# Per-token attention: the second product in fp32 on 32x32 tiles, and a new order for the start of the kernel

## What was changed

The second product takes the probabilities (transposed in 32x32 blocks) as fp32 weights and the fp32 value rows as the moving operand, for each group of four tokens as four matmuls on the four diagonal 32x32 tiles of TensorE. All bf16 splits of probabilities and values, the block-diagonal placing, GpSimd's memsets, the copies and transposes of the output and its folding go; VectorE transposes the result straight from PSUM. Scores move one gate/up group later. The q and k groups of one index now share a PSUM bank, and ScalarE rounds group u+1 ahead of the second part of group u. VectorE makes gated product 0 and 1 around the preparing of the down weights. At the start x is loaded first; the one-hot matrix is made from the indices already loaded and is transposed by TensorE; all three groups of scales are chosen inside the convolution, after its steps 1, 3 and 5; the nibbles of k-row 2 are unpacked earlier.

```diff
-    GROUP_AFTER = 2
+    GROUP_AFTER = (1, 3, 5)
@@ SyncE's loads; ScalarE's queue now loads sh, x's second tile and the table
-        sp.dma_start(sh[:], index_in).then_inc(index_loaded, 16)
         sp.dma_start(xin[0:P, 0, :], x[0:P, :]).then_inc(x_in[0], 16)
-        for r in range(KD):
-            sp.dma_start(tab[P // KD * r:P // KD * r + G_GU, :], gu_table[:, r % 2 * GU_COLS // 2:(r % 2 + 1) * GU_COLS // 2]).then_inc(tab_in, 16)
         sp.dma_start(idf[:], ident).then_inc(ident_in, 16)
+        t = NTC - 1
+        sp.dma_start(xin[0:tile_rows(t), t, :], x[t * P:t * P + tile_rows(t), :]).then_inc(x_in[t], 16)
...
@@ TensorE, start
-        pe.wait_ge(tab_in, 16 * KD)
-        pe.wait_ge(choice_chain, 4)
-        for n in range(2):
-            scales_chosen(n)
         pe.wait_ge(ident_in, 16)
-        pe.wait_ge(group_out, KD)
+        pe.wait_ge(choice_chain, 1)
+        pe.transpose(ps[:, XT, 0:P], near[:].rearrange("p r g -> p (r g)"), idf[:]).then_inc(choice_chain, 1)
+        pe.wait_ge(choice_chain, 3)
         transposes_in()
...
-                    if j * KD + k == GROUP_AFTER:
-                        pe.wait_ge(xT_act, KD // 2)
-                        pe.wait_ge(xT_dve, KD // 2)
-                        scales_chosen(2)
+                    if j * KD + k in GROUP_AFTER:
+                        scales_chosen(GROUP_AFTER.index(j * KD + k))
@@ layer 1, GpSimd
         for u in range(NQK):
             last_qk(u)
-            g = slice(u % NQ * (NG // NQ), (u % NQ + 1) * (NG // NQ))
-            pool.memset(vb[:, u // NQ, g].rearrange("p g n q w d -> p (g n q w d)").bitcast(U32), 0).then_inc(s_["zeroed1"], 1)
-        for c in range(NCH):
-            v_rest(c)
-            v_last(c)
@@ layer 1, ScalarE
+        qk_high(0)
         for u in range(NQK):
-            qk_parts(u)
-        v_first(0)
-        v_mid(0)
-        v_first(1)
-        gate_tanh(0)
-        v_mid(1)
+            if u + 1 < NQK:
+                qk_high(u + 1)
+            qk_mid(u)
@@ layer 1, VectorE
+        value_rows(1)
+        gated(0)
         d_prepared()
-        gated(0)
+        gated(1)
         d_summed()
...
         def fold(c):
-            dve.wait_ge(s_["otr_full"], c + 1)
...
+            dve.wait_ge(s_["av_done1"], c + 1)
+            dve.transpose(ct[:, c, :, :].rearrange("p d h -> p (d h)"), ps[:, OUT + c, :]).then_inc(s_["ct_ready"], 1)
@@ layer 1, TensorE
+            if t == NCH - 1 and u >= NQ:
+                pe.wait_ge(s_["r_ready"], u - NQ + 1)
...
         def weighted(c):
-            pe.wait_ge(s_["pl_ready"], c + 1)
...
-                for n in range(3):
-                    pe.matmul(out_g, v_hm, p3[n], start=(n == 0), stop=False, skip_group_check=True)
-                last = pe.matmul(out_g, v_l0, p3[0], start=False, stop=True, skip_group_check=True)
+            pe.wait_ge(s_["T_ready"], c + 1)
+            pe.wait_ge(s_["vT_ready"], NCH)
+            for g in range(NG):
+                for q in range(TPG):
+                    own = slice(32 * q, 32 * q + 32)
+                    last = pe.matmul(ps[own, OUT + c, :].rearrange("p (d g) -> p g d", g=NG)[:, g, :], T[own, c, g * H1:(g + 1) * H1],
+                                     vT[own, c, :].rearrange("p (d g) -> p g d", g=NG)[:, g, :], start=True, stop=True, skip_group_check=True)
```

More of the change, by code:

```diff
@@ L89 @@
 N_INDEX = KD + FT
-C_SHIFT, C_LOW, C_ONES, C_GROUP, C_WRAPPED, N_CONTROL = N_INDEX, N_INDEX + 1, N_INDEX + 2, N_INDEX + 3, N_INDEX + 4, N_INDEX + 5
+C_SHIFT, C_LOW, C_ONES, C_COUNT, N_CONTROL = N_INDEX, N_INDEX + 1, N_INDEX + 2, N_INDEX + 3, N_INDEX + 3 + G_GU
 B_CONV, B_Q, B_K, B_V, B_O, B_Q1, B_K1 = 0, 3, 11, 19, 27, 28, 32
@@ L151, in layer0 @@
 def layer0(nc, ctx, at, ps, x, w_conv_in, w_rest_in, bias_f, proj_b, base_b, ident, ident_bf, causal, iota8,
-           w1_in, gu_packed_in, gu_table, gu_zeros, index_rows, d_packed_in, d_table, index_in, keep):
+           w1_in, gu_packed_in, gu_table, gu_zeros, d_packed_in, d_table, index_in, keep):
     x1, idf, w_conv, xin, w1, gu, idx, w1_loaded, w, dpk, sh, bf = (keep[n] for n in "x1 idf w_conv xin w1 gu idx w1_loaded w_rest dpk sh bf".split())
@@ L164, in layer0 @@
     tab, = at.row(at.stage + 4 * (KD * LC + 3 * L + 2 * NPAIR * L), (("tab", [P, GU_COLS // 2], F32),))
-    ir, near, same, chosen = at.row(at.stage + 4 * (KD * LC + 3 * L + 2 * NPAIR * L + 3 * HG * P + 2 * HG * P + NPAIR * L), (
-        ("ir", [P, P], I32), ("near", [P, P], F32), ("same", [P, P], F32), ("chosen", [P, P], F32)))
+    near, chosen = at.row(at.stage + 4 * (KD * LC + 3 * L + 2 * NPAIR * L + 3 * HG * P + 2 * HG * P + NPAIR * L), (
+        ("near", [P, KD, P // KD], F32), ("chosen", [P, P], F32)))
     idb = sb("idb", [P, P], BF16)
@@ L200, in layer0 @@
     gu_in = [sem(f"gu_in{k}") for k in range(KD)]
-    rows_in, tab_in, choice_chain, group_full, group_out = (sem(n) for n in "rows_in tab_in choice_chain group_full group_out".split())
+    tab_in, choice_chain, group_full, group_out = (sem(n) for n in "tab_in choice_chain group_full group_out".split())
     zeroed, kh_zeroed, mhalf_set, brow_ready = sem("zeroed"), sem("kh_zeroed"), sem("mhalf_set"), sem("brow_ready")
@@ L284, in packed @@
             sp.dma_start(pk[:, k, :], gu_packed_in[:, k * GU_COLS // 4:(k + 1) * GU_COLS // 4]).then_inc(packed_in[k], 16)
-        sp.dma_start(sh[:], index_in).then_inc(index_loaded, 16)
         sp.dma_start(xin[0:P, 0, :], x[0:P, :]).then_inc(x_in[0], 16)
-        for r in range(KD):
-            sp.dma_start(tab[P // KD * r:P // KD * r + G_GU, :], gu_table[:, r % 2 * GU_COLS // 2:(r % 2 + 1) * GU_COLS // 2]).then_inc(tab_in, 16)
         sp.dma_start(idf[:], ident).then_inc(ident_in, 16)
-        sp.dma_start(w_conv[:, 0:CONV_LOAD], w_conv_in[:, 0:CONV_LOAD]).then_inc(conv_in[0], 16)
-        for n in range(1, N_CONV_LOADS):
+        t = NTC - 1
+        sp.dma_start(xin[0:tile_rows(t), t, :], x[t * P:t * P + tile_rows(t), :]).then_inc(x_in[t], 16)
+        for n in range(N_CONV_LOADS):
             c = slice(n * CONV_LOAD, (n + 1) * CONV_LOAD)
             sp.dma_start(w_conv[:, c], w_conv_in[:, c]).then_inc(conv_in[n], 16)
-            packed(n - 1)
+            if n < KD - 1:
+                packed(n)
         sp.dma_start(bf[:], bias_f).then_inc(const_in, 16)
@@ L334, in on_pool @@
         pool.memset(mhalf[:], -0.5).then_inc(mhalf_set, 1)
-        pool.wait_ge(mhalf_set, 1)
+        pool.memset(near[:], 0.0).then_inc(mhalf_set, 1)
+        pool.wait_ge(mhalf_set, 2)
         pool.wait_ge(index_ready, 1)
-        for k in range(SELECTED):
-            gather(k)
+        gather(0)
         for n, c in enumerate((slice(0, 1), slice(1, NTC))):
@@ L341, in on_pool @@
             pool.tensor_tensor(rstd[:, c], veps[:, c], mhalf[:, c], ALU.pow).then_inc(rstd_ready, 1)
+        for k in range(1, SELECTED):
+            gather(k)
         pool.wait_ge(xn_ready, NTC)
@@ L381, in spread_out @@
                 act.wait_ge(group_full, KD * n + r + 1)
-                act.activation(gu[:, r // 2, c + first:c + end], ps[:, CHOICE[n][r], 0:end - first], ACT.Copy).then_inc(group_out, 1)
+                act.activation(gu[:, r // 2, c + first:c + end], ps[:, XT + r, 0:end - first], ACT.Copy).then_inc(group_out, 1)
         def bias(col, r=slice(0, P)):
@@ L416, in outputs @@
                                bias=bias(B_V + 2 * hg + hp)).then_inc(o_ready, 1)
-        act.dma_start(ir[:], index_rows).then_inc(rows_in, 16)
-        for t in range(1, NTC):
-            act.dma_start(xin[0:tile_rows(t), t, :], x[t * P:t * P + tile_rows(t), :]).then_inc(x_in[t], 16)
-        for n in range(2):
-            spread_out(n)
+        act.dma_start(sh[:], index_in).then_inc(index_loaded, 16)
+        act.dma_start(xin[0:P, 1, :], x[P:2 * P, :]).then_inc(x_in[1], 16)
+        for r in range(KD):
+            act.dma_start(tab[P // KD * r:P // KD * r + G_GU, :], gu_table[:, r % 2 * GU_COLS // 2:(r % 2 + 1) * GU_COLS // 2]).then_inc(tab_in, 16)
+        act.wait_ge(choice_chain, 2)
+        act.activation(chosen[:], ps[:, XT, 0:P], ACT.Copy).then_inc(choice_chain, 1)
         def projected(t):
@@ L429, in on_act @@
             act.activation(xT[:, k, :], ps[:, XT + k, 0:LC], ACT.Copy).then_inc(xT_act, 1)
-        spread_out(2)
+        for n in range(len(GROUPS)):
+            spread_out(n)
         act.wait_ge(const_in, 16 * N_CONST)
@@ L493, in choose @@
         def choose():
[L494 to L503, removed]
+            dve.wait_ge(index_chain, I_STEPS)
+            dve.wait_ge(mhalf_set, 2)
+            groups = sh[:, C_COUNT:C_COUNT + G_GU].bitcast(F32).unsqueeze(1).broadcast_to([P, 2, G_GU])
+            for k in range(SELECTED):
+                e = dve.tensor_scalar(near[:, 2 * k:2 * k + 2, 0:G_GU], groups, gf[:, k:k + 1], None, ALU.is_equal)
+            e.then_inc(choice_chain, 1)
         def indices():
@@ L617, in on_dve @@
         keep["tile_steps"] = (tile_sum, tile_moments)
+        indices()
         choose()
-        indices()
```

(176 more changed lines are left out.)

38 lines of the change are left out of this document (8 added, 30 removed).

## The computation

```python
# x: (4, 512, 512) fp32.  Layer 0: layernorm, convolution, block attention, mixture-of-adapters FFN.
x = x + L0_attn(layernorm(x)) + L0_ffn(layernorm(x))
# Layer 1: attention over the 32 heads of each single token, and an int4 FFN.
xn = layernorm(x)
q = (xn @ wq.T + bq).reshape(B, S, 32, 16)          # k and v alike
scores = einsum('bshd,bstd->bsht', q, k) / sqrt(16)  # a 32x32 matrix per token
probs = softmax(scores, -1)
context = einsum('bsht,bstd->bshd', probs, v).reshape(B, S, 512)   # the "second product"
w_gu = sc[g_idx] * (nibbles - (zeros[g_idx] + 1))    # 512 x 2752; the rows of scales are looked up by g_idx
gate, up = split(xn @ w_gu)
x = x + context + (silu(gate) * up) @ w_down         # w_down: 1376 x 512, int4 too
```

## Baseline

| what | us |
| --- | --- |
| median of 3 runs | 194.72 (194.57 to 201.27) |
| the profiled execution: own time, span of its slowest core | 194.9, 193.1 |
| PE busy, share of the span | 167.5, 87% |
| the table of scales, which TensorE waits for, has landed at | 9.79 |
| the last piece of x is normalised at | 12.74 |
| convolution: next 54 records after the first 18 | 11.86 |
| output transposes, one token tile (L1288), twice | 0.87 |

### Its profile

One profiled execution on the slowest core, in us unless ns is written; L12 is line 12 of the kernel. 1 busy time (PEld: TensorE's weight loads), 2 busy tenths in 40 slices (PEclk: granted clock), 3 DMA queues, 4 the chain that ended last, 5 costly groups with the idle time before them and its releaser, 6 DMA issues.

```text
span 193.1 us, 3192 instructions; the slowest of 8 cores (190.9 to 193.1 us)
## 1 busy us (share of the span) xinstructions
PE 167.5 (87%) x1255; PEld 125.7 (65%) x1258; DVE 113.5 (59%) x211; ACT 61.5 (32%) x167; POOL 66.3 (34%) x64
## 2 busy tenths in 40 slices
PE   0089999999989999779999991499999999999993
PEld 0037788787765666449779580388777777978740
DVE  2545579736783853337916244699765978252512
ACT  2054030545683446220014153665202335020000
POOL 0466000000262598355608488640012374030300
PEclk9999999999999999999999999579999999999999
DMA  2999999999998006633712299660000000000002
GB/s 35 262 309 285 314 331 331 315 317 326 252 223 320 11 0 154 152 72 82 167 52 83 82 231 260 141 185 3 3 3 0 0 0 3 0 5 3 0 0 109
DMA packets 10531, 26.18 MB, mean 136 GB/s; under 512 B 1634, under 2 KB 5090, under 8 KB 9748
## 3 DMA queue, kind: packets, MB, share of 16 engines
q1 hardware_dynamic: 8928, 18.79, 34.5%
q0 software_dynamic: 1296, 6.85, 12.5%
q10 hardware_dynamic: 292, 0.33, 0.5%
HBM read 23.87 MB, written 2.10 MB: 134 GB/s over the span
## 4 chain that ended last, share of the span: by engine, by line
PE 79%; ACT 6%; POOL 4%; DMA 4%; DVE 3%; issue 2%; SPq 1%; DVEq 0%; ACTq 0%
PE ps L1303 17%; PE ps L1312 10%; PE ps L691 10%; PE ps L1240 8%; DMA tab<-gu_table 4%; PE ps L1248 4%; PE ps L757 4%; PE ps L1259 3%; PE ps L772 2%; PE ps L1276 2%; PE ps L795 2%; PE ps L675 2%; PE ps L807 2%; POOL vb L997 2%; PE ps L736 2%
## 5 line engine op out<-in xcount | busy, mean ns | idle before, releaser
L1303 PE MATMUL ps<-xT,gu 128*128 128x256 f32 x176 | 42.0, 396 | 7.0 <-DVE h L1176 7.0
L1303 PEld LDWEIGHTS ps<-xT,gu 128*128 128x128 f32 x176 | 35.1, 200 | 16.0 <-DVE h L1176 7.4
L351 POOL TENSOR_TENSOR prob<-prob,rsum 128x512 f32<-128x512 f32 x8 | 8.4, 1044 | 42.2 <-DVE rsum L595 42.0
L1312 PE MATMUL ps<-d,h 128*128 128x512 f32 x44 | 20.6, 601 | 0.0
L691 PE MATMUL ps<-xT,w_conv 128*128 128x256 f32 x72 | 19.0, 430 | 0.2 <-ACT xT L429 0.2
L691 PEld LDWEIGHTS ps<-xT,w_conv 128*128 128x128 f32 x72 | 15.5, 219 | 3.4 <-issue 0.5
L1171 DVE SCALAR_TENSOR_TENSOR gs<-th,ps 128x256 f32<-128x256 f32 x11 | 4.6, 420 | 20.4 <-ACT th L1056 20.4
L1240 PE MATMUL ps<-xT,w 128*128 128x128 f32 x128 | 14.8, 276 | 0.6 <-ACT xT L1060 0.6
L1240 PEld LDWEIGHTS ps<-xT,w 128*128 128x128 f32 x128 | 14.4, 192 | 1.1 <-issue 0.6
L406 ACT ACTIVATE prob<-ps,nmx 128x128 f32<-128x128 f32 x32 | 11.3, 367 | 11.3 <-DVE nmx L589 10.6
L270 DVE SCALAR_TENSOR_TENSOR gu<-pk,gu 128x1408 f32<-128x1408 uint8 x8 | 12.6, 1621 | 2.9 <-ACT gu L382 2.9
(11 more groups left out here) (144 smaller groups left out, 307.7 us busy)
## 6 DMA issues: line engine op xcount, KB each, us to landing
w<-w_in SPq DMA_DIRECT2D x3, 1024.0 KB, 11.3
w_rest<-w_rest_in SPq DMA_DIRECT2D x5, 512.0 KB, 20.0
w_conv<-w_conv_in SPq DMA_DIRECT2D x4, 576.0 KB, 10.8
qk_dram<-qk SPq DMA_DIRECT2D x8, 192.0 KB, 2.7
qb<-qk_dram SPq DMA_DIRECT2D x6, 256.0 KB, 4.9
kb<-qk_dram SPq DMA_DIRECT2D x6, 256.0 KB, 5.2
pk<-gu_packed_in SPq DMA_DIRECT2D x4, 352.0 KB, 14.4
w_rest<-w_rest_in SPq DMA_DIRECT2D x1, 1024.0 KB, 19.4
```

Source lines behind the costliest of these rows:

```text
L351: pool.tensor_tensor(pv, pv, spread(rsum[:, s % 3, :], P), ALU.mult).then_inc(prob_ready, 1)
L1303: last = pe.matmul(ps[:, MM + m % 2, up * L:(up + 1) * L], gu_tile(m, k, up), xT[:, k, :], start=(k == 0), stop=(k == KD - 1))
L1312: last = pe.matmul(ps[:, ACC + t, :], h[:, n % NH, t * P:(t + 1) * P], d[:, n, 0:D], start=(n == 0), stop=(n == FT - 1), skip_group_check= ...
```

## Timing with the edit

New time over old: 1.012, so slower.

The changed kernel takes 198.16 us in the median of five runs (196.61 at best) against 194.7 us before. The ratio is 1.012, with a 95% interval of 1.008 to 1.016. So it is slower by some 1.2%, where 187.9 us was forecast. Its profiled execution took 196.79 us, with a span of 194.5 us on core 6 and of 189.0 to 194.5 us over the cores (before: 194.9 us, 190.9 to 193.1). In some executions, whatever the kernel, the cores of one die show a lower granted clock and a longer time; the ratio leaves these out, and since the kernel before and the run with the start alone had such a die in every execution on the chip of the experiments, those two are read there on their other cores, and the times of the other runs are set beside 194.7 us.

A forecast was written before the change was run, and what follows sets the result against it. TensorE was taken to bound the kernel at all three places, through its idle time and own work. Layer 1's idle time -9.2, the start -0.7 and the second product +3.1 sum to -6.8, so 187.9 us, range 184.0 to 192.0.

The forecast's parts named there:

- layer 1's idle time: Layer 1: the 7.0 us wait for the first gated product and 2.7 us of clock behind it go; net -9.2 us.
- the second product: Layer 1: 8.1 us with output transposes before; new one 5.6 us per tile of 256 fp32 records; net +3.1 us.
- the start: Layer 0: convolution starts near 13.7 instead of 16.66 us (-3.0), two more scale groups inside it cost 2.3; net -0.7 us.
- The shared PSUM banks: Layer 1: may make the last projections wait for some 0.5 us, counted within the net -9.2 us.
- The way to a slower kernel that was named: Second product: fp32 on small tiles runs at 65 ns a record, costing 33 us instead of 8.1; time about 210 us.

## Afterwards

### Why the prediction was wrong

The change was forecast to save 6.8 us, to 187.9 us; it cost 1.2%. The main cause is in layer 1: the second product stalls twice in its middle, 4.1 us in all, and what runs behind the stalls runs at half clock, another 4.3 us. Cut into halves between gate/up groups, with all else as changed, the product has neither loss, and the kernel takes 187.71 us instead of 198.16. That this is the time forecast is chance: the new wait named next is still in it, and the product's work costs less than it was priced at. The second cause is a wait of 0.5 to 3.5 us by core for the k parts of the scores. With the k stores issued ahead of the q loads the kernel takes 191.99 us; with both edits it takes 183.88 us, below the forecast.

Term by term, on the slowest cores: layer 1's idle time was put at -9.2 and came to -9.2; the wait ahead of the scores and the clock behind it stood in no term and cost 4.8; the second product was put at +3.1 and cost 5.8 (1.5 itself, 4.3 behind it); the start was put at -0.7 and came to 0. That turns -6.8 into +1.4. So two steps failed: the way of k from the split to the scores was left out, and the second product had a price for its work only, none for a stop in its middle or for the clock behind it.

**The idle time in layer 1: right.** The forecast said that 7.0 us of waiting for the first gated product and 2.7 us of clock behind it go. They went: four gate/up groups run in 13.98 us without a gap, where two of them took 9.57 us behind the gap. The shared PSUM banks cost 0.5 us, as forecast.

**What the faster q/k split sets off: the step that was left out.** The split ends at 109.97 us, 7.5 us earlier than before (117.46), and the forecast stopped there. The scores need more: SyncE stores the parts and loads them back in one order, four q stores, six q loads, four k stores, six k loads. The k stores were issued from 112.99 us, behind the q loads, and the last of them took 7.0 us to land; the k loads went out from 121.96 us, where before the change they went out from 120.84, and the last k part landed at 132.5 us instead of 129.8. So the faster split brought k nothing, while TensorE, rid of its gap, came to the scores earlier, at 129.1 us, and waited until 132.6 on the slowest core. The gain was partly turned into a new wait. On the cores that waited 2.2 to 3.5 us the down product behind the scores took 3.1 to 3.4 us instead of 1.9; with 0.5 to 1.6 us of waiting it took 1.9. (With the second product in halves a wait of 1.2 us was followed by the lower clock too, and one of 1.9 us was not.) With the stores ahead of the loads the wait is zero on all eight cores.

**The second product: the size was wrong, and what it does to its neighbours was not seen.** It was priced at 5.6 us a token tile, by the rate of the scores and a margin. The work itself is far cheaper: a half takes 1.20 us for 64 matmuls of two records, 9.4 ns a record, so 2.4 us a tile against 3.2 us (and 0.87 us of output transposes) before. But in one piece a tile took 4.8 us, since TensorE ran for 1.6 us, stood for 1.8 to 2.5 us with nothing that the profile shows to wait for, and finished at half clock; that this total is near the price is chance. That it ran out of loaded code is an inference from four things: the 512 instructions of a tile in a row stall and 256 in a row do not (1.20 us for a half, without a gap); the stall has no releasing engine or transfer of data; the only DMA packets in that stretch are four of instructions, 0.07 MB; and on all eight cores and both tiles the stall comes at the same place of the code and ends 1.3 to 1.6 us after one of these packets, which begins within 0.6 us of its start. The Trainium skill's page "Runtime: NRT & Kernel Launch", section "Instruction fetch mechanics", says that code is streamed in 16 KiB blocks of 256 instructions and that the cost of a block boundary is mostly hidden. The size of the packets agrees (0.07 MB in four); on this reading the cost was not hidden here, 4.1 us in all.

The forecast named no cost of clock behind the product. The rows show it: granted clock 1.00 in the tiles before the stall, 0.50 in the 1.25 us behind it and in the down product. The Trainium skill's page "TensorE: Matmul & The Clock Gate", section "Part 1: The HAM clock gate (the "warmup" mystery)", says that the clock goes between full and half rate by how busy the engine has lately been; the trace agrees, with 1.00 and 0.50 around the stall. What the tiny tiles add to the stall's effect was not separated: all sixteen stalls of 1.8 to 2.5 us were followed by a slow down product (3.1 to 3.7 us), while the wait of 2.1 to 2.4 us in layer 0 was followed by slow work on two of the eight cores only. A half of 1.20 us without a stall does not lower the clock.

**The start: forecast -0.7 us, measured 0 on the slowest core.** The sum looked for the cost at the convolution's start and at the scales inside it. The start was better than forecast (11.51 us, not 13.7) and the convolution ended 3.9 us earlier on the slowest core, but the adapter projection behind it needs odd keys from VectorE, which stood behind 3.2 us of weight scaling, and VectorE's scaling began at 25.20 us in both kernels, since the last group of scales comes at the same time, 23.72 us. On that core TensorE waited 2.14 us and lost the other 1.8 us to the lower clock behind that wait: the adapter projection took 2.98 us (1.97 before) and the next one 1.67 (0.88). Another core lost it in the same way; on the other six the clock stayed, but there the convolution ended later, at 32.9 to 34.5 us, and the wait alone took up the gain. The new start alone, with the old layer 1, gained nothing and rather lost some (the median span was 192.55 us, against 191.8 before). With the odd keys made first, on top of both repairs, the wait is gone and the time goes from 183.88 to 182.24 us.

**The way to a slower kernel that was named did not happen.** It was fp32 on small tiles at 65 ns a record; a record took 9.4 ns.

### What to carry to other kernels

When a wait is taken out of the bounding engine, follow the next consumer back through its whole chain, the issue order of the DMA queue included: a producer that ends 7.5 us earlier helps nothing if its store stands behind other transfers. Price a block of very short instructions by its count of instructions as well as by its work, and look at what runs behind it; cut into pieces between long matmuls, the same work cost 4 x 1.20 us here with no stall and no loss of clock. And a gain early in the kernel counts only if the engine that feeds the next step, here VectorE, is not itself on a fixed schedule.

### What the runs showed of the hardware

- 256 fp32 records on 32x32 tiles took 2.4 us in two pieces (9.4 ns a record), half the time a record of the scores (2.45 us for 128 bf16 matmuls of 96x32, 19 ns).
- 512 of these tiny TensorE instructions in a row stopped for 1.8 to 2.5 us on every core and both token tiles, and went on 1.3 to 1.6 us after a 16 KB packet of instructions had come; 256 in a row did not stop.
- About 2 us of idle time was often, not always, followed by a granted clock below full: 0.50 behind the stall in the second product; 0.68 in the 3.0 us behind the 2.14 us wait in layer 0 of the slowest core, but full-speed work behind the same wait on six of the eight cores.
